# Graph network of two layers: spreading products over all 128 columns, and last products for two row tiles at once

## The edit

The spreading products take all 128 columns of `turned` where they took 66; what stands in the further columns is not read. In the last stage one unit holds 14 tiles: a transpose turns two tiles of `h` at once (128 columns) straight out of `h`, without the copy by GpSimd, and one product with a block-diagonal `w_out` (128 x 128, `w_m` twice) gives both tiles' results. The bias is no longer a row of the product: VectorE adds it from `b_out` in one instruction, and a second one takes the maximum and adds `xs`. There are seven units instead of 14 batches, and each store holds 14 tiles.

```diff
--- before.py
+++ after.py
@@ -122,7 +122,8 @@
         w_src = sb("w_src", [FEAT, F2])
         w_dst = sb("w_dst", [FEAT, F2])
         w_edge = sb("w_edge", [P, F2])
-        w_out = sb("w_out", [FEAT + 1, FEAT])
+        w_out = sb("w_out", [P, P])
+        b_out = sb("b_out", [P, FEAT])
 
 
         BP = BATCH * P
@@ -139,6 +140,9 @@
         spread = [batch_of(scratch, 3), batch_of(flat, 2)]
         stage = [batch_of(flat, 0), batch_of(flat, 1)]
         rows_out = [batch_of(scratch, 2), batch_of(scratch, 3)]
+        UNIT = 2 * BATCH
+        UNITS = NT // UNIT
+        results = [a.rearrange("p m (t f) -> p (m t) f", t=2) for a in rows_out]
         hot = [batch_of(pick[:, :, :, :].rearrange("p q j c -> p (q j c)"), n) for n in range(2)]
         squares = [flat[:, 0:(NT // 2) * FEAT].rearrange("p (k f) -> p k f", f=FEAT),
                    scratch[:, 0:(NT // 2) * FEAT].rearrange("p (k f) -> p k f", f=FEAT)]
@@ -259,7 +262,7 @@
         q_done = sem("q_done")
         q_kept = sem("q_kept")
         q_stored = [sem(f"q_stored_{s}") for s in range(PARTS)]
-        f_staged = sem("f_staged")
+        f_summed = sem("f_summed")
         f_turned = sem("f_turned")
         f_copied = sem("f_copied")
         f_done = sem("f_done")
@@ -355,8 +358,9 @@
                 sp.dma_start(dst_ap[:, FEAT:F2], w_s[a[0]:a[1]]).then_inc(weights_loaded, 16)
             sp.dma_start(w_edge[EDIM:EDIM + 1, 0:FEAT], b_f).then_inc(weights_loaded, 16)
             sp.dma_start(w_edge[EDIM:EDIM + 1, FEAT:F2], b_s).then_inc(weights_loaded, 16)
-            sp.dma_start(w_out[0:FEAT, :], w_m).then_inc(weights_loaded, 16)
-            sp.dma_start(w_out[FEAT:FEAT + 1, :], b_m).then_inc(weights_loaded, 16)
+            sp.dma_start(w_out[0:FEAT, 0:FEAT], w_m).then_inc(weights_loaded, 16)
+            sp.dma_start(w_out[FEAT:F2, FEAT:F2], w_m).then_inc(weights_loaded, 16)
+            sp.dma_start(b_out[:, :], b_m.to_broadcast([P, FEAT])).then_inc(weights_loaded, 16)
 
 
             for n, (a, z1) in enumerate(HALVES):
@@ -444,22 +448,15 @@
                 load_group(g, g % 2)
 
 
-            def store_result(b, s):
-                sp.wait_ge(f_kept, b + (CREDIT + 1))
-                sp.dma_start(out[bass.ds(b * BP, BP), :].rearrange("(k p) f -> p k f", p=P),
-                             rows_out[s][:, :, 0:FEAT]).then_inc(out_stored[s], 16)
-
-            with sp.Fori(0, NBATCH // 2 - 1) as b:
-                for s in range(2):
-                    store_result(b * 2 + s, s)
-            store_result(NBATCH - 2, 0)
-            sp.wait_ge(f_kept, CREDIT + NBATCH)
-            last = (NBATCH - 1) * BP
-            sp.dma_start(out[last:NT_FULL * P, :].rearrange("(k p) f -> p k f", p=P),
-                         rows_out[1][:, 0:BATCH - 1, 0:FEAT]).then_inc(out_stored[1], 16)
-            sp.dma_start(out[NT_FULL * P:NODES, :], rows_out[1][0:NREST, BATCH - 1, 0:FEAT]).then_inc(out_stored[1], 16)
-            sp.wait_ge(out_stored[0], 16 * (CREDIT + NBATCH // 2))
-            sp.wait_ge(out_stored[1], 16 * (CREDIT + NBATCH // 2 + 1))
+            for u in range(UNITS):
+                at, rows_at = u * UNIT * P, results[u % 2]
+                full = min(UNIT, NT_FULL - u * UNIT)
+                sp.wait_ge(f_kept, u + (CREDIT + 1))
+                sp.dma_start(out[at:at + full * P, :].rearrange("(k p) f -> p k f", p=P),
+                             rows_at[:, 0:full, :]).then_inc(out_stored[u % 2], 16)
+            sp.dma_start(out[NT_FULL * P:NODES, :], results[(UNITS - 1) % 2][0:NREST, UNIT - 1, :]).then_inc(out_stored[(UNITS - 1) % 2], 16)
+            for n in range(2):
+                sp.wait_ge(out_stored[n], 16 * (CREDIT + len(range(n, UNITS, 2)) + ((UNITS - 1) % 2 == n)))
 
 
         @block.gpsimd
@@ -535,13 +532,6 @@
                     gather_group(HOPS * SHARED_AT + g, HOPS * GROUPS + g, q, src_table, F2)
             pool.wait_ge(sums_added, (HOPS + 1) * TILES + CREDIT)
             batches(pool, [stage_batch], HOPS * NBATCH)
-
-            def stage_rows(n, k, s):
-                pool.wait_ge(f_turned, n + (CREDIT - 1))
-                nc.gpsimd.tensor_copy(stage[s][:, :, 0:FEAT], h[:, bass.ds(n * BATCH, BATCH), :]).then_inc(f_staged, 1)
-
-            pool.wait_ge(batch_kept, CREDIT + (HOPS + 1) * NBATCH)
-            batches(pool, [stage_rows])
 
 
         @block.scalar
@@ -732,13 +722,15 @@
 
             act.wait_ge(sums_added, (HOPS + 1) * TILES + CREDIT)
             batches(act, [stage_batch, copy_turned], HOPS * NBATCH)
-            act.wait_ge(residual_done, 1)
-
-            def copy_rows(n, k, s):
-                act.wait_ge(f_turned, n + (CREDIT + 1))
-                nc.scalar.copy(turned[s][0:FEAT, :, :], ps_a[s][0:FEAT, :, :]).then_inc(f_copied, 1)
-
-            batches(act, [copy_rows])
+
+            def copy_rows(u):
+                act.wait_ge(f_turned, u + (CREDIT + 1))
+                if u >= 2:
+                    act.wait_ge(f_done, u - 1)
+                nc.scalar.copy(turned[u % 2], ps_a[u % 2]).then_inc(f_copied, 1)
+
+            for u in range(UNITS):
+                copy_rows(u)
 
 
         @block.tensor
@@ -807,7 +799,7 @@
                 pe.wait_ge(spread_ready, n + 1)
                 pe.wait_ge(batch_kept, n + (CREDIT - 1))
                 for m in range(BATCH):
-                    mm = pe.matmul(ps_b[s][:, m, 0:FEAT + 2], spread[s][:, m, :], turned[s][:, m, 0:FEAT + 2], start=True, stop=True)
+                    mm = pe.matmul(ps_b[s][:, m, :], spread[s][:, m, :], turned[s][:, m, :], start=True, stop=True)
                 mm.then_inc(batch_done, 1)
 
             with pe.Fori(0, HOPS) as hop:
@@ -852,7 +844,7 @@
                     mm = pe.matmul(ps_b[b % 2][:, m, :], acc[0:FEAT, at:at + P], w_dst[:, :], start=True, stop=True)
                 mm.then_inc(q_done, 1)
 
-            pe.wait_ge(weights_loaded, 16 * 10)
+            pe.wait_ge(weights_loaded, 16 * 11)
             for b in range(NBATCH + 1):
                 if b < NBATCH:
                     turn_nodes(b)
@@ -909,21 +901,27 @@
 
             batches(pe, [turn_batch, spread_batch], HOPS * NBATCH)
 
-            def turn_rows(n, k, s):
-                pe.wait_ge(f_staged, n + 1)
-                pe.sem_inc(pe_passed, 1)
+            def turn_rows(u):
+                if u >= 2:
+                    pe.wait_ge(f_copied, u - 1)
                 for m in range(BATCH):
-                    mm = pe.transpose(ps_a[s][0:FEAT, m, :], stage[s][:, m, 0:FEAT], ident[:, :])
+                    k = u * UNIT + 2 * m
+                    mm = pe.transpose(ps_a[u % 2][:, m, :], h[:, k:k + 2, :].rearrange("p t f -> p (t f)"), ident[:, :])
                 mm.then_inc(f_turned, 1)
 
-            def last_products(n, k, s):
-                pe.wait_ge(f_copied, n + 1)
-                pe.wait_ge(f_kept, n + (CREDIT - 1))
+            def last_products(u):
+                pe.wait_ge(f_copied, u + 1)
+                pe.wait_ge(f_kept, u + (CREDIT - 1))
                 for m in range(BATCH):
-                    mm = pe.matmul(ps_b[s][:, m, 0:FEAT], turned[s][0:FEAT + 1, m, :], w_out[:, :], start=True, stop=True)
+                    mm = pe.matmul(ps_b[u % 2][:, m, :], turned[u % 2][:, m, :], w_out[:, :], start=True, stop=True)
                 mm.then_inc(f_done, 1)
 
-            batches(pe, [turn_rows, last_products])
+            pe.wait_ge(batch_kept, CREDIT + (HOPS + 1) * NBATCH)
+            for u in range(UNITS + 1):
+                if u < UNITS:
+                    turn_rows(u)
+                if u:
+                    last_products(u - 1)
 
 
         @block.vector
@@ -938,6 +936,7 @@
                 dve.wait_ge(dve_chain, count[0])
 
             step(v.memset(w_edge[:, :], 0.0))
+            step(v.memset(w_out[:, :], 0.0))
             v.memset(xs[:, NT_FULL, :], 0.0).then_inc(tail_zeroed, 1)
             dve.sem_inc(sums_added, CREDIT)
             dve.sem_inc(p_kept, CREDIT)
@@ -1228,19 +1227,19 @@
                 v.tensor_tensor(to, to, ps_b[s][:, :, 0:FEAT], ALU.add).then_inc(batch_kept, 1)
 
             batches(dve, [make_spread, add_batch], HOPS * NBATCH)
-            dve.wait_ge(batch_kept, CREDIT + (HOPS + 1) * NBATCH)
-            step(v.memset(turned[0][FEAT:FEAT + 1, :, :], 1.0))
-            v.memset(turned[1][FEAT:FEAT + 1, :, :], 1.0).then_inc(residual_done, 1)
-
-            def result(n, k, s):
-                dve.wait_ge(f_done, n + 1)
-
-                dve.wait_ge(out_stored[s], (n - s) * 8 + 16 * CREDIT)
-                v.scalar_tensor_tensor(out=rows_out[s][:, :, 0:FEAT], in0=ps_b[s][:, :, 0:FEAT], scalar=0.0,
-                                       in1=xs[:, bass.ds(n * BATCH, BATCH), :],
+
+            def result(u):
+                dve.wait_ge(f_done, u + 1)
+                dve.wait_ge(out_stored[u % 2], u // 2 * 16 + 16 * CREDIT)
+                v.tensor_tensor(results[u % 2], ps_b[u % 2].rearrange("p m (t f) -> p (m t) f", t=2),
```

(8 more changed lines are left out.)

## The program it belongs to

```python
def _layernorm(x, axis=-1, eps=1e-05):
    m = jnp.mean(x, axis=axis, keepdims=True)
    v = jnp.var(x, axis=axis, keepdims=True)
    return (x - m) / jnp.sqrt(v + eps)
...
# x (12500, 64) f32; src, dst (400000,) int32, sorted by dst; edge_attr (400000, 32); edge_weight (400000,)
    def _L0_gnn_ref(x, edge_weight, src, dst):
        h = x
        for _ in range(K_HOPS):                       # K_HOPS = 3
            msg = h[src] * edge_weight[:, None]
            h = jax.ops.segment_sum(msg, dst, num_segments=N_NODES)
        return h

    def _L1_gnn_ref(x, edge_attr, Wf, bf, Ws, bs, Wm, bm, edge_index):
        z = jnp.concatenate([x[dst], x[src], edge_attr], axis=-1)
        msg = jax.nn.sigmoid(z @ Wf + bf) * jax.nn.softplus(z @ Ws + bs)
        agg = jax.ops.segment_sum(msg, dst, num_segments=x.shape[0])
        h = agg + x
        return jax.nn.relu(h @ Wm + bm)               # Wm (64, 64), bm (64,)
...
    h = jnp.maximum(_layernorm(x, axis=-1), 0.0)
    x = x + _L0_gnn_ref(h, edge_weight, src, dst)
    h = jnp.maximum(_layernorm(x, axis=-1), 0.0)
    x = x + _L1_gnn_ref(h, edge_attr_32, L1_gnn_Wf, ..., edge_index)
    return x
```

## Where the time went without the edit

| | us |
|---|---|
| median of 3 runs (lowest, highest) | 16066.06 (16064.66, 16091.98) |
| the profiled execution, its own time | 16088.93 |
| its span in the profile | 16087.1 |
| VectorE busy, share of the span | 46% |
| GpSimd busy, share of the span | 74% |
| TensorE busy, share of the span | 59% |
| granted TensorE clock, mean over the span | 0.594 |
| chain that ended last: the gathers of L472 on GpSimd | 65% of the span |
| chain that ended last: products of L810 and of L923 | 1% and under 1% of the span |
| spreading products (L810), from one batch's start to the next, after the convolution | 3.75 |
| the same in the first hop, 3963.11 to 3971.02 for two batches | 3.95 |

### Profiler output for the unedited kernel

One profiled execution on the slowest core, in us unless ns is written; L12 is line 12 of the kernel. 1 busy time (PEld: TensorE's weight loads), 2 busy tenths in 40 slices (PEclk: granted clock), 3 DMA queues, 4 the chain that ended last, 5 costly groups with the idle time before them and its releaser, 6 DMA issues.

```text
span 16087.1 us, 297063 instructions
## 1 busy us (share of the span) xinstructions
PE 9475.7 (59%) x42864; PEld 5572.9 (35%) x42864; DVE 7354.7 (46%) x18759; ACT 5517.3 (34%) x16754; POOL 11833.2 (74%) x12629
## 2 busy tenths in 40 slices
PE   4555555555555555555555555555566677676677
PEld 2222222223222222222322222222246566666666
DVE  4333333333333333333333333333347777777776
ACT  2333333333333333333333333333334444444443
POOL 6777777776777777777677777777747777777775
PEclk5555555555555555555555555555558888888887
DMA  2111111111111111111111111111126666666664
GB/s 59 27 27 27 27 27 27 27 27 30 27 27 27 27 27 27 27 27 27 30 27 27 27 27 27 27 27 27 27 69 175 170 171 170 170 171 170 170 171 119
DMA packets 1095509, 1024.02 MB, mean 64 GB/s; under 512 B 367087, under 2 KB 876175, under 8 KB 1094269
## 3 DMA queue, kind: packets, MB, share of 16 engines
q0 software_dynamic: 396224, 508.91, 16.2%
q1 hardware_dynamic: 698242, 505.22, 11.3%
q10 hardware_dynamic: 416, 4.43, 0.1%
HBM read 983.81 MB, written 33.60 MB: 63 GB/s over the span
## 4 chain that ended last, share of the span: by engine, by line
POOL 65%; issue 24%; DMA 4%; DVE 2%; PE 2%; POOLq 2%; DVEq 0%; ACT 0%; ACTq 0%; SPq 0%
POOL gathered L472 65%; DMA gathered<-src_table,idx 2%; DMA gathered<-h_table,idx 1%; PE psum L810 1%; DVE psum L1181 1%; POOLq L476 1%; POOLq L477 1%; DVE acc L1045 0%; POOLq L321 0%; PE psum L923 0%; POOLq L478 0%; PE psum L881 0%; DVEq L1032 0%; DMA xs<-x 0%; PE psum L834 0%
## 5 line engine op out<-in xcount | busy, mean ns | idle before, releaser
L472 POOL DMA_INDIRECT gathered<-h_table,idx x9225 | 8766.1, 950 | 2914.4 <-issue 2846.0
L787 PE MATMUL psum<-pick,msg 128*65 128x128 f32 x18750 | 6342.9, 444 | 5300.7 <-ACT msg L596 5063.4
L1045 DVE TENSOR_TENSOR acc<-acc,psum 65x128 f32 (+1 forms) x12500 | 3531.1, 282 | 6407.1 <-PE psum L787 5062.9
L596 ACT ACTIVATE msg<-gathered,w 128x64 f32<-128x64 f32 x9225 | 3208.7, 348 | 7872.5 <-DMA gathered<-h_table,idx 7869.2
L787 PEld LDWEIGHTS psum<-pick,msg 128*65 128x65 f32 x18750 | 2778.3, 209 | 8864.9 <-issue 7075.6
L472 POOL DMA_INDIRECT gathered<-src_table,idx x3125 | 2961.4, 948 | 1080.3 <-issue 980.9
L1027 DVE TENSOR_TENSOR pick<-psum,rel 128x640 f32<-128x640 f32 x2500 | 2054.2, 822 | 1323.3 <-issue 1322.0
L879 PE MATMUL psum<-w,scratch 128*128 128x128 bf16 x9375 | 1207.6, 246 | 1187.2 <-DVE msg L1196 1169.7
L881 PE MATMUL psum<-w_edge,attr 128*128 128x128 f32 x6250 | 1648.8, 352 | 0.0
L879 PEld LDWEIGHTS psum<-w,scratch 128*128 128x128 bf16 x9375 | 863.2, 112 | 1400.4 <-DVE msg L1196 1303.4
L881 PEld LDWEIGHTS psum<-w_edge,attr 128*128 128x128 f32 x6250 | 1167.2, 233 | 0.0
(11 more groups left out here) (141 smaller groups left out, 2173.7 us busy)
## 6 DMA issues: line engine op xcount, KB each, us to landing
w<-dst_by_rank SPq DMA_DIRECT2D x3125, 96.0 KB
gathered<-h_table SPq DMA_DIRECT2D x15360, 0.2 KB
gathered<-h_table,idx POOLq DMA_INDIRECT x9225
first_dst<-rel_rows SPq DMA_DIRECT2D x625, 160.0 KB
gathered<-src_table,idx POOLq DMA_INDIRECT x3125
attr<-attr_t SPq DMA_DIRECT2D x625, 80.0 KB
h_table<-h SPq DMA_DIRECT2D x42, 224.0 KB
dst_by_rank<-scratch SPq DMA_DIRECT2D x10, 672.0 KB, 3.6
```

Source lines behind the costliest of these rows:

```text
L472: pool.indirect_dma_start(out=out_ap, out_offset=None, in_=table, in_offset=bass.IndirectOffsetOnAxis(ap=index, axis=0)).then_inc(done, 16)
L596: nc.scalar.activation(msg[:, q % SLOTS, j, 0:FEAT], gathered[:, at, 0:FEAT], ACT.Copy, scale=w[:, bass.ds(t + j, 1)]).then_inc(slot_free, 1)
L787: pe.matmul(ps_sums[slot][0:FEAT + 1, j, :], msg[:, slot, j, :], pick[:, numbers, j, :], start=True, stop=True).then_inc(sums_ready, 1)
L1045: v.tensor_tensor(to, to, ps_sum[j][0:height], ALU.add).then_inc(sums_added, 1)
```

## Timing with the edit

Run time stayed within half a per cent, down by 0.4%.

| | us |
|---|---|
| before, median of 7 runs (lowest, highest) | 16089.14 (16063.25, 16091.98) |
| after, median of 7 runs (lowest, highest) | 16014.15 (16013.81, 16020.35) |
| ratio after to before, 95% interval | 0.996 (0.9949 to 0.9972) |
| span of the profiled execution, before and after | 16087.1 and 16011.7 |
| mean granted TensorE clock, before and after | 0.594 and 0.600 |

The kernel became faster by 0.40%, between 45 and 82 us. The interval is that wide because the runs of the kernel before lie at two levels, 16061 to 16066 and 16088 to 16097 us in all runs on record; the traces shown are of executions near the two medians (16088.93 and 16013.81 us), and their spans differ by 75.4 us.

A forecast was written before the change was run, and what follows sets the result against it. It took TensorE, busy at clock 0.50 in a chain with ScalarE and VectorE, as the epilogues' bound. Gains 38 + 37 - 1 = 74 us, shaded to 70, gave 15996 us, 8 in 10 between 15968 and 16045.

The forecast's parts named there:

- Wide products at the full clock: Spreading epilogues: 128-column products run at clock 1.00 as in the node projection, 14 in 1.83 us instead of 3.20.
- The gain of the epilogues: Four spreading epilogues, 56 batches: 0.85 us less a batch, 48 us, cut to 38 us.
- 1.37 and 0.4 us: Savings at 2.4 GHz in the spreading epilogues: 1.37 us from the products, an estimated 0.4 from seven turns.
- its deduction of 10: Epilogues: 48 us lowered to 38 for each epilogue's start at the low clock and for falls of the clock.
- the chain assumed for the hops: Spreading loop: copy, compares, products, turn in sequence, two batches per round of about 7.5 us.
- The last stage, 63 us to 26: After the last addition: seven units at 2.78 us of PE, 19.5 us, plus some 6 to fill and drain; 37 less.
- the sum of 74: Whole kernel: 38 us from epilogues plus 37 from the last stage, minus about 1 for the doubled last store.
- The strongest way to the other side: Clock stays at 0.50: epilogues 26 us more, last stage 45 us, 18 less, so 16074 us; no separate chance given.

## Afterwards

### Why the prediction was right, and where it was not

**The main cause is the granted clock of TensorE.** Before, all four spreading epilogues and the last stage ran at 0.50 of 2.4 GHz, although PE's records are busy for 35.1 of 36 us in the epilogue of the convolution. With the spreading products over 128 columns instead of 66 and nothing else changed, the clock rose to 1.00 after one or two batches: the epilogues fell from 231.9 to 194.0 us, the old last stage from 66.3 to 38.7, and the kernel from 16090.9 to 16021.77 us (ratio 0.9959, 0.9945 to 0.9973). What the rewriting of the last stage adds to that is 38.7 - 29.1 = 9.6 us. The transposes, unchanged in shape, show that it is the clock: seven took 0.96 us before and 0.60 after.

The Trainium skill says the same of the two levels, on its page "TensorE: Matmul & The Clock Gate", section "What's actually happening": the throttled state is the default, and activity releases the gate. The traces agree as to the levels, 0.50 and 1.00. They also have stretches in which PE's records are busy throughout and the clock stays low: with four unused wide products added to the seven narrow ones of each batch, 20 us in hop 2 were fully busy at 0.50. So why the products of 128 columns lift the clock here, where those of 66 don't, these runs leave open.

**Wide products at the full clock, 1.83 us for 14 as in the node projection: right.** They took 1.82 us.

**The gain of the epilogues, 0.85 us a batch and 38 us in all: the sum was right, its even spread was not.** (Half of the forecast's own 1.37 and 0.4 us is 0.89 and not 0.85, 50 us in 56 batches and not 48, before its deduction of 10.) The traces have 39.4 us: 14.1 in the convolution's epilogue, 1.0 us a batch, and 9.9, 7.0 and 8.4 in those of the hops, 0.6 us a batch. The step that failed is the chain assumed for the hops: copy of the transposed batch, compares, products, transposes. In a hop ScalarE also keeps the batch, and stages the next one, ahead of the copy that the compares wait for. The kernel after, in hop 1 (L621 and L622 keep, L611 stages, L617 copies):

```profile
3986.32 0.60 PE L794 MATMUL psum<-ident,gathered 65*128 65x65 f32 x7
3986.62 0.17 ACT L621 COPY node_rank<-psum 128x7 f32 x1 [0.98 <-PE psum L802]
3986.72 0.53 ACT L622 COPY h<-psum 128x448 f32 x1
...
3987.74 0.70 ACT L611 COPY gathered<-acc 65x128 f32 x3 [0.48 <-issue]
...
3988.34 0.53 ACT L617 COPY scratch<-psum 128x455 f32<-128x455 f32 x1
3989.11 1.37 DVE L1051 TENSOR_SCALAR scratch<-iota,nbase,scratch 128x128 f32<-128x128 f32 x5 [1.35 <-ACT scratch L617]
```

The transposes end at 3986.92 and are copied at 3988.34; VectorE waits 1.35 us. The chain that ended last passes the same way, from the products' end over ScalarE's keeping, staging and copying (3986.52 to 3988.88) to the compares. A batch of the hops took about 3.2 us at the full clock, one after the convolution 2.64. In hops 2 and 3 the clock also fell again, to 0.66 at the lowest. The 10 us that the forecast took off for such falls and for cold starts happened to make up for the difference: that the sum came right was in part luck.

**The last stage, 63 us to 26, with TensorE at 2.78 us a unit: the gain was right (37.2 us measured with the stores, 36 forecast), the limit was not.** A unit (14 tiles) cost TensorE 2.33 us, since its transposes and products overlap in the records where the forecast added them. What held the stage was a wait that the forecast did not have: from the third unit on a result waits for the store two units back, 3.64 us in the chain that ended last, and two units take 5.99 us. With a third result buffer the stage took 23.9 us instead of 29.1.

**That the gain of the last stage comes from its new form: only a quarter of it, counted behind the wide products.** The forecast counted 37 us for the new stage beside 38 for the epilogues, and the sum of 74 is what came (75). But the order of the two halves decides who gets the clock's part. The wide products alone gave 69 us; the new last stage alone, with narrow spreading products, gave 37 (16054.01 us, ratio 0.9982), as its clock rose from 0.50 to 1.00 within about 4 us; together they gave 75.

**The strongest way to the other side, the clock staying at 0.50 and 16074 us: didn't happen**, though its price for wide products at the low clock, up to 3.66 us for 14, was near: 3.35 were measured.

**The predicted time, 15996 us, lies 18 us below the measured 16014.15: the base was off by more than the gain.** The forecast took 70 us from 16066, the median of three runs; in seven runs the kernel before has its median at 16089. So the base was 23 us low and the gain, 75, was 5 us above the forecast. The base lay at the lower of two levels, while the rows that the forecast was worked out from came from an execution of 16088.93 us, at the upper one; against 16063 us, at the lower level, the gain is 49 us. What parts the two levels, near 16063 and 16090 us, stays open: three traces were all of the higher one, with 66 us for the last stage at 0.50. The old last stage at the full clock would be 27.6 us shorter, which is the size of the gap, but no trace shows it.

### What to carry to other kernels

Where TensorE looks busy all the time, look at its granted clock before counting instructions: here the clock was worth 27.6 us to the last stage and its rewriting another 9.6, and an instruction whose shape didn't change, shown at both levels, tells the clock from the shape. Price a change of the clock by the loop that remains, not by the products: here the compares, ScalarE's order and a store's buffer each kept part of it. A clock raised in one stage carried into the next one here (0.97 in an untouched last stage, against 0.50), so the parts of such a change need not add: 69 and 37 us alone gave 75 together.

### What the runs showed of the hardware that was not expected

An old stage with products of 64 columns, which ran at 0.50 from start to end when it began there (66.3 us), held 0.97 when it began at the full clock (38.7 us). The same instructions in the same loop thus ran at two speeds, each over nearly the whole stage, and the only edit that parts the two kernels is in the loops ahead of it. And a loop of mixed products, four wide ones added to seven narrow ones in each batch, was at 0.50 through the whole second hop's epilogue (79.0 us), and after the convolution, in the same execution, at 0.50 for its first 30 us and at 0.96 to 1.00 from there on.

Nor do 128 columns bring the full clock by themselves. In the kernel before, products of 128 columns over 64 rows, which project the columns of `acc` behind the node projection, ran at 0.50 with PE's records busy for 9.5 of 10 us (stretch, busy us of PE, PEld, DVE, ACT, POOL, granted clock, share and rate of DMA):

```profile
12020.00:12030.00 10.00, 9.53 (x45) 9.23 (x45) 6.56 (x7) 6.94 (x9) 7.83 (x8) 0.50 0.81 250
```

The node projection just ahead of them, which mixes products of that shape with products and transposes over 128 rows, was at 1.00 for all of 36 us.
